# Order of the weight unpacking in the first phase of a fused attention and MLP kernel

## The chip, the core and the metric
The kernel runs on one core of a Trainium2 chip, as one launch. The metric is the device time of that launch in microseconds. The host only lays arrays out; nothing is computed there.

## The reference
Sixteen batches of 256 tokens with 256 features are normalised (layer norm), and an attention and a gated MLP both read the normalised tokens. Their results are added to the input. The MLP has 2048 hidden units, and its three weight matrices are packed: an integer holds two 4-bit codes of a 16-entry table, and each block of 32 input features has a scale.

```python
low = W_packed & 15
high = W_packed >> 4 & 15
vals = NVFP4_LUT[idx]
vals = vals.reshape(N, K // block, block) * scales[:, :, None]
gate = jnp.einsum('th,nh->tn', xt, Wg)
up = jnp.einsum('th,nh->tn', xt, Wu)
gelu = jnp.tanh(0.7978845608028654 * (gate + 0.044715 * gate ** 3)) * gate * 0.5 + gate * 0.5
out = jnp.einsum('tn,hn->th', gelu * up, Wd)
```

The attention has 16 heads of 16, a latent of 64 for keys and values, and a causal window of 128 tokens with 16 tokens that stay visible.

## The kernel before
Each engine's program is written out by hand, in one Python function for each engine. All of them walk the same 260 slots: `slot(n)` says what the engine does in slot n, and semaphores tie the engines together. One slot is one MLP step: 128 hidden units against the 256 tokens of one batch. There are 16 steps for each of 16 batches, 256 in all. The engines run their slots in order and never reorder, so the place of a line in `slot` decides what an instruction stands behind.

Numbers are kept as pairs of 16-bit pieces, an upper one (`_hi`) and the rest (`_lo`), and a product takes three matrix products: upper by upper, upper by lower, lower by upper.

- **TensorE.** `gate_up(n)` makes the gate and the up half of one step in one of three PSUM banks `gu`: 12 matrix products of 128x256, six for each half. `down(n - 4)`, six products, sums a step of four slots back into `acc` (batch 1 of the first two: into `r_ps`). Now and then a slot has products for the attention in bank `m`. `gate_up(n)` waits until VectorE's `gated(n - 3)` has emptied its bank.
- **ScalarE.** `gelus(n)` (L521) turns the gate half into `chain`; `intermediate_hi(n - 2)` (L537) makes the upper piece `i_hi` of a finished step; `weights_hi(c)` (L444) makes the upper pieces `w_hi` of a weight chunk.
- **VectorE.** `gated(n - 2)` (L773) multiplies `chain` by the up half into `inter`. It is what frees a `gu` bank.
- **GpSimd.** `intermediate_lo(n - 3)` (L371) makes the lower piece `i_lo`, for which `down` waits. It also has the two last steps of the layer norm, `inverse_deviation` (L355) and `norm_tokens` (L362).

**The first phase** is slots 0 to 31. In it the first two batches run side by side (the table `STEP`), so that a chunk of weights, 256 hidden units, lasts four slots. There are eight chunks, and VectorE unpacks them while the MLP steps run. I call four slots with one chunk a stage. Chunk c takes four VectorE calls: `shifted(c)` (L608, two instructions: codes to `moved`), `valued(c)` (L617: `value`), `scaled(c)` (L629: `wf`, values by scales), and, after ScalarE's `weights_hi(c)`, `weights_lo(c)` (L639: `w_lo`). `moved` and `value` have one buffer, `wf` has two. In a stage with slots 4k to 4k+3 the chunk is c = k + 2: `shifted` in the first slot, `valued` in the second, `scaled` in the third, `weights_lo` last in the fourth. Chunks 0 and 1 are unpacked ahead of slot 0. For chunks 0 to 2 the scales are spread over the partitions by TensorE (`spread_scales`, L895, into `so`); from chunk 3 on they come by DMA (`sc`). SP loads chunk c once `scaled(c - 3)` is done.

Two more things stand ahead of slot 0. GpSimd zeroes `v_pad`, 2048 words in each of 128 partitions (L433), between the two first batches' normalisations. VectorE makes the lower piece of the tokens, `tokens_lo` (L634, `xT_lo`), for batch 0, and for batch 1 in slot 1; `gate_up(2)` is the first step of batch 1 and waits for it.

From slot 32 on the attention's heads run beside the MLP steps, and no weights are unpacked.

Of the kernel before, what the change touches and what calls it, by code (L numbers as in the profile page):

```python
# [30 lines left out]
B, S, D = 16, 256, 256  # L31
# [81 lines left out]
def layer(nc, x, wq, wkv, wk, wv, wo, packed, scales, out):  # L113
    ctx = ExitStack()
    with ctx:
# [235 lines left out]
        def _(pool):  # L351
# [80 lines left out]
            norm_tokens(0, 1)  # L432
            nc.gpsimd.memset(v_pad[:, :, :, :, :, :].rearrange("p c a t h d -> p (c a t h d)").bitcast(F32), 0.0).then_inc(padded, 1)  # L433
            inverse_deviation(1)
# [7 lines left out]
        def _(act):  # L442
# [96 lines left out]
            def slot(n):  # L539
# [18 lines left out]
                if 2 * STEPS < n <= STEPS * B:  # L558
                    tanhs(n - 1)
                if n < 2 * STEPS:  # L560
                    gelus(n)
                elif n < STEPS * B:
                    squares(n)
# [4 lines left out]
                for h in heads[1:]:  # L568
                    exponentials(h)
                    pieces_hi(h)  # L570
                if n % 4 == 2 and n // 4 + 2 < CHUNKS:
                    weights_hi(n // 4 + 2)
                if n == 4:
# [23 lines left out]
        def _(dve):  # L597
# [184 lines left out]
            def slot(n):  # L782
# [5 lines left out]
                if c < CHUNKS:  # L788
                    if n % 4 == 0:
                        shifted(c)  # L790
                    if n % 4 == 1:
                        valued(c)
                    if n % 4 == 2:
                        scaled(c)
                for h in heads[:1]:
                    maximum(h, 0)
# [45 lines left out]
                if 2 * STEPS + 2 <= n < STEPS * B + 2:  # L842
                    intermediate_hi(n - 2)

            stats(0)
            moments(0)
# [8 lines left out]
            valued(1)  # L855
            scaled(1)
            dve.wait_ge(const_ready, 4)
            for n in range(SLOTS):
# [5 lines left out]
        def _(pe):  # L864
# [85 lines left out]
            def gate_up(n):  # L950
                b, i = STEP[n]
                if i == 0:
                    pe.wait_ge(x_split, b + 1)
                if b < 2:
                    pe.wait_ge(w_ready, i // 2 + 1)
                if n > 2:
                    pe.wait_ge(inter_done, n - 2)
                cols = slice(P * (i % 2), P * (i % 2) + P)
                for which in (GATE, UPW):
                    op = product(gu[n % 3][:, S * which:S * which + S],  # L960
                                 [p for t in range(KT) for p in
                                  pieces((w_hi[:, i // 2, t, which, cols], w_lo[:, i // 2, t, which, cols]), xT(b, t))])
                op.then_inc(gu_done, 1)
# [138 lines left out]
```

## Time and profile before

| what | us |
|---|---|
| time, median of 3 runs | 731.25 (729.74 to 731.37) |
| the profiled execution | 731.46 |
| its span in the trace | 729.7 |
| TensorE busy | 696.7 (95%) |
| VectorE busy | 612.0 (84%) |
| ScalarE busy | 592.3 (81%) |
| GpSimd busy | 472.6 (65%) |

The profile names the engines PE (TensorE; PEld is its weight load), DVE (VectorE), ACT (ScalarE), POOL (GpSimd) and SP (the engine that issues the DMAs). A line number is that of the kernel before, and of helpers it is the helper's: all matrix products have L868, all upper pieces L444. A tile's name without its buffer number tells the work: `gu` is a gate and up product, `moved` a shift of codes. The span is the time between the first and the last instruction in the trace.

### The profile page before, as it was taken

Reading aid. Unit: us, or ns where it says so; the run is one execution under the profiler, and the core shown is the slowest. Engines: PE = TensorE matmul, PEld = TensorE weight load, DVE = VectorE, ACT = ScalarE, POOL = GpSimd, SP = SyncE. Lnnn points to the kernel's source line nnn. Section 1 sums busy time; section 2 is a strip of 40 time slices with the busy share of each in tenths; the row PEclk is TensorE's granted clock in tenths of the full one; section 3 lists DMA queues with packets and bytes.
Section 4 is the critical chain, followed back from the end, with each engine's and each line's share of the span. In section 5 each row is a group of like instructions: output and inputs, shape, how many; then the busy total and the mean of one; then the engine's idle time right before and its main releaser. Section 6 shows DMA issues by size and latency. Waiting matters only on the chain.

```text
span 729.7 us, 21738 instructions
## 1 busy us (share of the span) xinstructions
PE 696.7 (95%) x7404; PEld 589.1 (81%) x7404; DVE 612.0 (84%) x2252; ACT 592.3 (81%) x1938; POOL 472.6 (65%) x606
## 2 busy tenths in 40 slices
PE   4888999999999999999999999999999999999997
PEld 2677888878788888888888878888888887878886
DVE  7888479788979888888888897888888979888875
ACT  4544588888989898988898889888898988888962
POOL 5356457675766667676767676766676766666753
PEclk9999999999999999999999999999999999999999
DMA  5420429675866776797659676978577957787460
GB/s 176 133 86 16 146 49 227 132 172 113 203 132 157 158 174 132 139 180 180 146 117 218 116 171 143 178 157 175 117 178 121 207 113 166 133 174 145 88 117 15
DMA packets 247177, 103.97 MB, mean 142 GB/s; under 512 B 203780, under 2 KB 241156, under 8 KB 247068
## 3 DMA queue, kind: packets, MB, share of 16 engines
q1 hardware_dynamic: 247068, 102.60, 66.1%
q8 instruction: 59, 0.97, 0.5%
q14 instruction: 50, 0.41, 0.2%
HBM read 31.27 MB, written 20.97 MB: 72 GB/s over the span
## 4 chain that ended last, share of the span: by engine, by line
PE 65%; DVE 18%; issue 8%; ACT 4%; POOL 3%; DMA 1%; DVEq 0%; SPq 0%; POOLq 0%; ACTq 0%
PE gu L868 30%; PE acc L868 15%; PE so L868 5%; PE m L868 5%; PE so L1008 4%; PE r_ps L868 3%; DVE chain L760 3%; DVE probs L747 3%; DVE inter L773 2%; DVE i_hi L780 2%; DVE chain L754 2%; POOL p_pieces L378 2%; ACT probs L508 1%; DVE moved L608 1%; ACT w_hi L444 1%
## 5 line engine op out<-in xcount | busy, mean ns | idle before, releaser
L371 POOL TENSOR_TENSOR i_lo<-inter,i_hi 128x256 f16<-128x256 f32 x256 | 183.8, 718 | 237.9 <-DVE i_hi L780 194.8
L868 PE MATMUL gu<-xT_hi,w_hi 128*128 128x256 f16 x1024 | 280.5, 274 | 12.1 <-DVE inter L773 8.2
L508 ACT ACTIVATE probs<-probs,nmax 128x128 f32<-128x128 f32 (+1 forms) x512 | 230.0, 450 | 63.2 <-DVE nmax L747 60.1
L868 PE MATMUL gu<-xT_lo,w_hi 128*128 128x256 f16 x1024 | 280.0, 273 | 0.0
L868 PE MATMUL gu<-xT_hi,w_lo 128*128 128x256 f16 x1024 | 280.0, 273 | 0.0
L747 DVE CUSTOM_DVE_ANT_0 probs<-so,mask 128x128 f32<-128x128 f32 (+1 forms) x512 | 176.9, 351 | 74.4 <-PE so L868 64.5
L378 POOL TENSOR_TENSOR p_pieces<-probs,p_pieces 128x384 f16<-128x384 f32 x256 | 233.8, 915 | 5.4 <-ACT p_pieces L444 2.1
L444 ACT ACTIVATE p_pieces<-probs 128x384 f16<-128x384 f32 x256 | 131.4, 513 | 3.9 <-ACT probs L508 0.4
L868 PE MATMUL acc<-w_hi,i_hi 128*128 128x256 f16 x480 | 130.9, 273 | 1.3 <-POOL i_lo L371 0.9
L868 PE MATMUL acc<-w_lo,i_hi 128*128 128x256 f16 x480 | 130.8, 273 | 0.0
L868 PE MATMUL acc<-w_hi,i_lo 128*128 128x256 f16 x480 | 130.8, 273 | 0.0
L868 PEld LDWEIGHTS gu<-xT_hi,w_hi 128*128 128x128 f16 x1024 | 100.3, 98 | 32.2 <-issue 11.3
L868 PEld LDWEIGHTS gu<-xT_hi,w_lo 128*128 128x128 f16 x1024 | 100.5, 98 | 12.0
L868 PEld LDWEIGHTS gu<-xT_lo,w_hi 128*128 128x128 f16 x1024 | 100.5, 98 | 11.0
L773 DVE SCALAR_TENSOR_TENSOR inter<-chain,gu 128x256 f32<-128x256 f32 x256 | 105.1, 412 | 2.1 <-ACT chain L521 1.9
L508 ACT ACTIVATION_READ_ACCUMULATOR probs<-probs,nmax 128x1 f32 x512 | 96.5, 188 | 0.0
L754 DVE SCALAR_TENSOR_TENSOR chain<-chain,gu 128x256 f32<-128x256 f32 x224 | 93.0, 415 | 3.1 <-ACT chain L525 3.0
L780 DVE CAST i_hi<-inter 128x256 f16<-128x256 f32 x224 | 85.5, 381 | 10.2 <-DVE inter L773 0.5
L760 DVE SCALAR_TENSOR_TENSOR chain<-chain,gu 128x256 f32<-128x256 f32 x224 | 93.0, 415 | 1.0 <-ACT chain L530 0.5
L530 ACT ACTIVATE chain<-chain 128x256 f32<-128x256 f32 x224 | 90.0, 402 | 3.6 <-DVE chain L754 3.5
L868 PE MATMUL so<-k_stack,q_stack 128*128 128x128 f16 (+1 forms) x512 | 84.8, 247 | 8.1 <-DVE nmax L747 7.3
L525 ACT ACTIVATE chain<-gu 128x256 f32<-128x256 f32 x224 | 81.3, 363 | 6.7 <-PE gu L868 6.7
(93 smaller groups left out, 949.9 us busy)
## 6 DMA issues: line engine op xcount, KB each, us to landing
q_rows<-q_pieces SPq DMA_DIRECT2D x16, 512.0 KB, 3.5
k_rows<-k_pieces SPq DMA_DIRECT2D x32, 256.0 KB, 3.4
q_stack<-q_rows SPq DMA_DIRECT2D x16, 512.0 KB, 4.4
k_stack<-k_rows SPq DMA_DIRECT2D x32, 256.0 KB, 4.1
x_in<-x SPq DMA_DIRECT2D x16, 256.0 KB, 3.4
x_res<-x SPq DMA_DIRECT2D x16, 256.0 KB, 4.3
out<-o_sb SPq DMA_DIRECT2D x15, 256.0 KB, 3.0
pk<-packed SPq DMA_DIRECT2D x8, 384.0 KB, 4.6
```

Of the source, the lines that this page charges most:

```text
L371: nc.gpsimd.tensor_tensor(i_lo[:, n % 4, :], inter[:, n % 3, :], i_hi[:, n % 4, :], ALU.subtract).then_inc(i_split, 1)
L378: nc.gpsimd.tensor_tensor(pair[:, 3 * P:], probs[:, h % PROBS, :], pair[:, 0:3 * P], ALU.subtract).then_inc(p_split, 1)
L444: nc.scalar.activation(dst, src, ACT.Copy, scale=scale).then_inc(done, 1)
L508: op = nc.scalar.activation(probs[:, h % PROBS, c0:c1], probs[:, h % PROBS, c0:c1], ACT.Exp, bias=nmax[:, h % 4, t:t + 1], scale=-1.0, acc ...
L525: nc.scalar.activation(chain[:, n % 3, :], gu[n % 3][:, 0:S], ACT.Square, scale=GELU_CUBE ** 0.5 * MLP_DOWN).then_inc(sq_done, 1)
L530: nc.scalar.activation(chain[:, n % 3, :], chain[:, n % 3, :], ACT.Tanh, scale=GELU_SLOPE * MLP_DOWN).then_inc(th_done, 1)
L747: nc.vector.tensor_tensor_reduce(out=probs[:, h % PROBS, c0:c1], in0=sc_ps[:, c0:c1], in1=mask[:, c0:c1], scale=-1.0 / HD ** 0.5, scalar=3 ...
L754: nc.vector.scalar_tensor_tensor(out=chain[:, n % 3, :], in0=chain[:, n % 3, :], scalar=1.0, in1=gu[n % 3][:, 0:S], op0=ALU.add, op1=ALU.m ...
L760: nc.vector.scalar_tensor_tensor(out=chain[:, n % 3, :], in0=chain[:, n % 3, :], scalar=1.0, in1=gu[n % 3][:, 0:S], op0=ALU.add, op1=ALU.m ...
L773: nc.vector.scalar_tensor_tensor(out=inter[:, n % 3, :], in0=chain[:, n % 3, :], scalar=scale, in1=gu[n % 3][:, S:2 * S], op0=ALU.mult, op ...
L780: nc.vector.tensor_copy(i_hi[:, n % 4, :], inter[:, n % 3, :]).then_inc(i_hi_done, 1)
L868: op = nc.tensor.matmul(out_, w, moving, start=begin and j == 0, stop=end and j == len(terms) - 1, skip_group_check=loose)
```

## The change
Four edits, all in the first phase, though the last of them applies to every slot's product.

1. VectorE's `shifted(c + 1)` takes the third slot of a stage, `valued(c)` moves to the first and `scaled(c)` to the second. `shifted(2)` stands ahead of slot 0.
2. ScalarE's `weights_hi(c)` stands ahead of `gelus(n)` in its slot instead of after `intermediate_hi(n - 2)`.
3. `gate_up` takes the eight products with `w_hi` first and the four with `w_lo` last, over both halves, and waits for `w_hi` ahead of the first and for `w_lo` ahead of the ninth. Only the first product of the bank starts a sum.
4. `v_pad` is zeroed by VectorE as its first instruction, and no longer by GpSimd.

```diff
-            nc.gpsimd.memset(v_pad[:, :, :, :, :, :].rearrange("p c a t h d -> p (c a t h d)").bitcast(F32), 0.0).then_inc(padded, 1)
@@ ScalarE slot
+                if n % 4 == 2 and n // 4 + 2 < CHUNKS:
+                    weights_hi(n // 4 + 2)
                 if n < 2 * STEPS:
                     gelus(n)
@@
-                if n % 4 == 2 and n // 4 + 2 < CHUNKS:
-                    weights_hi(n // 4 + 2)
@@ VectorE slot
                     if n % 4 == 0:
-                        shifted(c)
+                        valued(c)
                     if n % 4 == 1:
-                        valued(c)
-                    if n % 4 == 2:
                         scaled(c)
+                    if n % 4 == 2 and c + 1 < CHUNKS:
+                        shifted(c + 1)
@@ VectorE ahead of slot 0
+            nc.vector.memset(v_pad[:, :, :, :, :, :].rearrange("p c a t h d -> p (c a t h d)").bitcast(F32), 0.0).then_inc(padded, 1)
             stats(0)
@@
             valued(1)
             scaled(1)
+            shifted(2)
@@ TensorE gate_up
-                    pe.wait_ge(w_ready, i // 2 + 1)
+                    pe.wait_ge(w_hi_done, i // 2 + 1)
@@
+                for which in (GATE, UPW):
+                    product(gu[n % 3][:, S * which:S * which + S],
+                            [(w_hi[:, i // 2, t, which, cols], x_piece) for t in range(KT) for x_piece in xT(b, t)],
+                            begin=which == GATE, end=False, loose=True)
+                if b < 2:
+                    pe.wait_ge(w_ready, i // 2 + 1)
                 for which in (GATE, UPW):
                     op = product(gu[n % 3][:, S * which:S * which + S],
-                                 [p for t in range(KT) for p in
-                                  pieces((w_hi[:, i // 2, t, which, cols], w_lo[:, i // 2, t, which, cols]), xT(b, t))])
+                                 [(w_lo[:, i // 2, t, which, cols], xT(b, t)[0]) for t in range(KT)],
+                                 begin=False, end=True, loose=True)
```

VectorE, one stage from the end of slot 11 to slot 15, where chunk 5 is unpacked; `inter` is `gated`. Before:

```order
L639 TENSOR_TENSOR w_lo<-wf,w_hi 128x1536 [waits w_hi_done]
L608 TENSOR_SCALAR moved<-pk 128x768 [waits value_ready,pk_loaded5]
L608 TENSOR_SCALAR moved<-pk 128x768
L773 SCALAR_TENSOR_TENSOR inter<-chain,gu 128x256 [waits gelu_first,i_split]
L658 BN_AGGR mv<-bn 128x2 [waits xn_ready,bn_done]
L658 BN_AGGR mv<-bn 128x2
L661 TENSOR_SCALAR nm<-mv 128x2 [waits aggr_done]
L662 TENSOR_SCALAR ve<-mv 128x2
L617 TENSOR_SCALAR value<-moved 128x1536 [waits decode,w_float4]
L773 SCALAR_TENSOR_TENSOR inter<-chain,gu 128x256 [waits gelu_first,i_split]
L629 SCALAR_TENSOR_TENSOR wf<-value,sc 128x1536 [waits value_ready,w_ready]
L773 SCALAR_TENSOR_TENSOR inter<-chain,gu 128x256 [waits gelu_first,i_split] x2
```

After, from the end of slot 11 to slot 15:

```order
L638 TENSOR_TENSOR w_lo<-wf,w_hi 128x1536 [waits w_hi_done]
L616 TENSOR_SCALAR value<-moved 128x1536 [waits decode,w_float4]
L772 SCALAR_TENSOR_TENSOR inter<-chain,gu 128x256 [waits gelu_first,i_split]
L657 BN_AGGR mv<-bn 128x2 [waits xn_ready,bn_done]
L657 BN_AGGR mv<-bn 128x2
L660 TENSOR_SCALAR nm<-mv 128x2 [waits aggr_done]
L661 TENSOR_SCALAR ve<-mv 128x2
L628 SCALAR_TENSOR_TENSOR wf<-value,sc 128x1536 [waits value_ready,w_ready]
L772 SCALAR_TENSOR_TENSOR inter<-chain,gu 128x256 [waits gelu_first,i_split]
L607 TENSOR_SCALAR moved<-pk 128x768 [waits value_ready,pk_loaded6]
L607 TENSOR_SCALAR moved<-pk 128x768
L772 SCALAR_TENSOR_TENSOR inter<-chain,gu 128x256 [waits gelu_first,i_split] x2
```

The two shifts of a chunk stood between the lower weight pieces and the next `gated`; now the value stands there, which has one instruction, and the shifts stand behind `scaled` and one `gated` and prepare the next chunk.

VectorE, the last instructions ahead of slot 0 and slots 0 to 3. Before:

```order
L629 SCALAR_TENSOR_TENSOR wf<-value,so 128x1536 [waits sc_spread,value_ready]
L608 TENSOR_SCALAR moved<-pk 128x768 [waits value_ready,pk_loaded2,const_ready]
L608 TENSOR_SCALAR moved<-pk 128x768
L639 TENSOR_TENSOR w_lo<-wf,w_hi 128x1536 [waits w_hi_done]
L617 TENSOR_SCALAR value<-moved 128x1536 [waits decode,w_float1]
L634 SCALAR_TENSOR_TENSOR xT_lo<-m,xT_hi 128x512 [waits x_hi_done]
L629 SCALAR_TENSOR_TENSOR wf<-value,so 128x1536 [waits sc_spread,value_ready,w_ready]
L773 SCALAR_TENSOR_TENSOR inter<-chain,gu 128x256 [waits gelu_first] x2
L639 TENSOR_TENSOR w_lo<-wf,w_hi 128x1536 [waits w_hi_done]
```

After:

```order
L628 SCALAR_TENSOR_TENSOR wf<-value,so 128x1536 [waits sc_spread,value_ready]
L607 TENSOR_SCALAR moved<-pk 128x768 [waits value_ready,pk_loaded2]
L607 TENSOR_SCALAR moved<-pk 128x768
L616 TENSOR_SCALAR value<-moved 128x1536 [waits decode,w_float1,const_ready]
L638 TENSOR_TENSOR w_lo<-wf,w_hi 128x1536 [waits w_hi_done]
L628 SCALAR_TENSOR_TENSOR wf<-value,so 128x1536 [waits sc_spread,value_ready,w_ready]
L633 SCALAR_TENSOR_TENSOR xT_lo<-m,xT_hi 128x512 [waits x_hi_done]
L607 TENSOR_SCALAR moved<-pk 128x768 [waits value_ready,pk_loaded3]
L607 TENSOR_SCALAR moved<-pk 128x768
L772 SCALAR_TENSOR_TENSOR inter<-chain,gu 128x256 [waits gelu_first] x2
L638 TENSOR_TENSOR w_lo<-wf,w_hi 128x1536 [waits w_hi_done]
```

Chunk 2's value moved up ahead of chunk 1's lower pieces, and its scaling now stands ahead of the lower piece of batch 1's tokens, where it stood behind it.

ScalarE, slots 5 to 7; `chain` is the gelu of a slot. Before:

```order
L444 ACTIVATE aw_hi<-aw 128x512 [waits aw_loaded1]
L521 ACTIVATE chain<-gu 128x256 [waits gu_done]
L537 ACTIVATE i_hi<-inter 128x256 [waits inter_done,down_done]
L444 ACTIVATE w_hi<-wf 128x1536 [waits w_float3]
L521 ACTIVATE chain<-gu 128x256 [waits gu_done]
L537 ACTIVATE i_hi<-inter 128x256 [waits inter_done,down_done]
```

After:

```order
L443 ACTIVATE aw_hi<-aw 128x512 [waits aw_loaded1]
L443 ACTIVATE w_hi<-wf 128x1536 [waits w_float3]
L520 ACTIVATE chain<-gu 128x256 [waits gu_done]
L536 ACTIVATE i_hi<-inter 128x256 [waits inter_done,down_done]
L520 ACTIVATE chain<-gu 128x256 [waits gu_done]
L536 ACTIVATE i_hi<-inter 128x256 [waits inter_done,down_done]
```

The upper pieces of chunk 3 stood behind the gelu and the upper piece of slot 6 and now stand ahead of both.

## Rows read from the trace of the kernel before

**Rows 1.** Busy time in windows; us: window, length, then busy by engine, clock, DMA

```profile
50.00:60.00 10.00, 8.71 (x77) 7.39 (x78) 8.35 (x15) 4.83 (x11) 8.25 (x7) 1.00 0.08 27
80.00:90.00 10.00, 10.00 (x94) 9.01 (x92) 3.65 (x13) 4.09 (x12) 4.82 (x9) 1.00 0.64 186
```

**Rows 2.** Waits, first 100 us: engine, line, releaser, total us, times, longest

```profile
PE gu L868 <- DVE inter L773: 6.9, 6, 1.9
```

**Rows 3.** Chain that ended last, first 110 us, in order: start us, us, what

```profile
50.28 1.47 PE gu L868 x12
...
54.44 1.38 ACT w_hi L444
...
56.02 1.50 issue
57.52 1.97 DVE moved L608 x2
59.49 0.34 DVE inter L773
...
59.96 1.47 PE gu L868 x12
...
70.18 1.47 PE gu L868 x12
...
77.33 1.31 PE gu L868 x12
78.64 0.66 PE acc L868 x6
...
89.55 0.48 PE m L903 x4
```

**Rows 4.** Timeline ahead of slot 0: start us, us, engine, line, what, idle before

```profile
3.69 0.75 DVE L650 BATCH_NORM_STATS2 bn<-x_in 128x6 f32<-128x256 f32 x2 [3.69 <-DMA x_in<-x]
...
7.42 2.87 DVE L617 TENSOR_SCALAR value<-moved 128x1536 uint16<-128x1536 uint16 x1
7.68 1.80 POOL L433 MEMSET v_pad<- 128x2048 f32 x1
...
14.74 1.75 DVE L639 TENSOR_TENSOR w_lo<-wf,w_hi 128x1536 f16<-128x1536 f32 x1
...
16.41 0.95 DVE L617 TENSOR_SCALAR value<-moved 128x1536 uint16<-128x1536 uint16 x1
...
16.64 0.37 PE L868 MATMUL gu<-xT_hi,w_hi 128*128 128x256 f16 x1 [1.52 <-DVE w_lo L639]
```

**Rows 5.** Timeline, slots 1 to 5

```profile
19.07 1.02 DVE L608 TENSOR_SCALAR moved<-pk 128x768 int32<-128x768 int32 x2
...
22.06 1.55 PE L895 MATMUL so<-sc,spread 24*128 24x512 f32 x4
...
23.25 0.68 DVE L634 SCALAR_TENSOR_TENSOR xT_lo<-m,xT_hi 128x512 f16<-128x512 f32 x1
23.85 1.74 DVE L629 SCALAR_TENSOR_TENSOR wf<-value,so 128x1536 f32<-128x1536 f16 x1
...
23.99 0.28 PE L868 MATMUL gu<-xT_hi,w_hi 128*128 128x256 f16 x1 [0.38 <-DVE xT_lo L634]
...
31.43 0.27 PE L868 MATMUL gu<-xT_hi,w_hi 128*128 128x256 f16 x1 [1.92 <-DVE inter L773]
...
32.50 1.00 DVE L634 SCALAR_TENSOR_TENSOR aw_lo<-aw,aw_hi 128x768 f16<-128x768 f32 x1
```

**Rows 6.** Timeline of VectorE, slots 10 to 12

```profile
42.04 1.89 DVE L629 SCALAR_TENSOR_TENSOR wf<-value,sc 128x1536 f32<-128x1536 f16 x1
...
48.30 1.50 DVE L608 TENSOR_SCALAR moved<-pk 128x768 int32<-128x768 int32 x2
```

**Rows 7.** Timeline of GpSimd, the same stretch

```profile
45.30 0.67 POOL L371 TENSOR_TENSOR i_lo<-inter,i_hi 128x256 f16<-128x256 f32 x1 [0.84 <-ACT i_hi L537]
47.27 1.65 POOL L371 TENSOR_TENSOR i_lo<-inter,i_hi 128x256 f16<-128x256 f32 x1 [1.29 <-ACT i_hi L537]
```

## The prediction, made before the result was known
> **What bounds the kernel now.** I read the busy time by windows first. At 50 to 60 us TensorE is busy 8.71 of 10 us, VectorE 8.35; at 80 to 90 us TensorE is busy all 10 [rows 1]. So something is to be had only in the first phase up to some 72 us. The waits say what: TensorE waits six times for VectorE's `gated`, 6.9 us in all [rows 2]. The chain of waits then shows one stage as a loop [rows 3]: `gate_up(13)` starts at 50.28; ScalarE gets to the upper weight pieces at 54.44, behind the gelu and the upper piece of slot 14; the lower pieces take VectorE until 57.52; the two shifts, 1.97; `gated`, 0.34; and `gate_up(17)` starts at 59.96. That is 9.68 us for four slots of which TensorE needs 1.31 + 0.66 each (1.965 from the pitch of 0.109 a product), 7.86. So each stage lasts as long as this loop, and both of the edits in the loop are on the path.
>
> From `gate_up(5)` at 31.43 [rows 5] to `gate_up(21)` at 70.18 [rows 3] are 38.75 us. TensorE's work there is 16 slots of 1.965, one transposition of 0.48 [rows 3] and two sets of six products for the attention at 0.66, together 33.2. The idle rest is 5.5 us. What comes after slot 21 follows TensorE's work up to slot 32, so a shift of `gate_up(21)` is carried to the end, and I take the end to move by exactly that.
>
> **Ahead of slot 5.** The first value takes 2.87 us from 7.42, a later one 0.95; GpSimd's zeroing of `v_pad` runs from 7.68 to 9.48 beside it [rows 4]. With the zeroing gone the first value ends at about 8.7 (0.95 and 0.3 for the rest of a GpSimd normalisation), 1.6 us sooner, and VectorE's row of work moves with it.
> In what follows an instruction on VectorE counts from its start to the next one's, 0.08 less than its row: value 0.87, lower pieces 1.67, scaling 1.67, shifts 0.94, `gated` 0.34 [rows 3 to 5]. The lower pieces of chunk 0 start at 14.74 - 1.6 = 13.1. Behind them: value and scaling of chunk 1 until 17.4, then shifts, value, lower pieces until 20.9, scaling of chunk 2 until 22.55, and only now the lower piece of batch 1's tokens, 0.6, which stood ahead of the scaling before [rows 5]. `gate_up(2)` starts at about 23.4 instead of 23.99: the 1.67 that it now stands behind take the 1.6 back, the shift that went elsewhere leaves 0.6. Then shifts 0.94, two `gated` 0.68, lower pieces 1.67, value 0.87, `gated` 0.34, 0.14 to TensorE and one collision with GpSimd of 0.48 (below): `gate_up(5)` at 28.4, 3.0 sooner.
> The zeroing itself is put where VectorE waits until 3.69 for the tokens [rows 4]. Its nearest row is GpSimd's 1.80: from about 0.7 it ends at 2.5, hidden. The other bound is zero. If it ran beyond 3.69, the rest would delay the first normalisation; a length of 3.6, twice the row, would cost at most 0.6.
> The Trainium skill, "VectorE: DVE Perf Modes", section "Zero memsets can be issued as uint32 (trn2)", gives a memset one cycle per element; for 2048 words at 0.96 GHz that is an estimate of 2.13 us, an end at 2.85, and the same sum.
>
> **What takes the place of the loop.** With the upper pieces ahead of the gelu, and scaled a slot earlier, ScalarE has done them when VectorE comes to the lower ones: the wait of about 1.5 us [rows 3] goes. The gelu behind them is some 0.2 later, but TensorE needs that slot's `gated` only two slots on. With value in place of shifts behind the lower pieces, `gated` comes 0.5 to 1 sooner. What is late next is VectorE itself, with no gap left: scaling 1.67, shifts 0.94, lower pieces 1.67, value 0.87, four `gated` 1.36, in all 6.5 a stage against TensorE's 7.86. That alone would leave TensorE the bound.
> But GpSimd's subtraction `i_lo`, four a stage, collides with it. Alone it takes 0.67, beside the lower pieces 1.65 [rows 7]; the shifts behind take 1.50 instead of 1.02 [rows 5, 6], so 0.48 is VectorE's price where its next instruction is one that collides. Where a `gated`, which does not, stands between, 0.34 of it is covered and 0.14 is left: the scaling takes 1.89 instead of 1.74 [rows 5, 6]. Before, the wait for ScalarE hid half of these; now none is hidden. Stage by stage, from one `gate_up` to the next:
> Slots 5 to 9: 6.5, the attention's lower pieces 0.92 [rows 5] and, for two thirds of the columns, an estimate of 0.7; collisions 0.48 twice and 0.14 three times. Together 9.55; before 9.6.
> Slots 9 to 13: 6.5, a layer norm's statistics 0.67 [rows 4], collisions 1.2. Together 8.35; before 9.2.
> Slots 13 to 17: TensorE 7.86 and 0.48; beside it GpSimd has three further steps, for the normalisation, for which the transposition waits, and VectorE is late for one `gated`. I take 1.3 for both, two further subtractions' worth: 9.65; before 9.7.
> Slots 17 to 21: TensorE's 7.86 and 1.32, 9.2, with slack on VectorE; before 10.2.
> The sum is 28.4 + 9.55 + 8.35 + 9.65 + 9.2 = 65.15 for `gate_up(21)`, before 70.18: 5.0 us. Of this 3.0 are from ahead of slot 5.
> The split of the products: only `gate_up(0)` gains by it, its eight upper products running while the lower pieces are made; `gate_up(2)` hangs on VectorE, so this is 0 at the end. Later it costs what changing between the two halves costs, three times in a slot instead of once. Twelve products with one change last 1.31, six with none 0.66 [rows 3]: zero as taken, 0.01 at most by the rounding, which over 512 further changes would be 5.1.
> The profiled execution took 731.46, 0.2 over the median; both move alike, so I forecast 731.25 - 5.0 = 726.3.
>
> **Rivals.**
> Full exclusion. The Trainium skill, "SBUF — State Buffer", section "Who interferes with whom", says that VectorE and GpSimd share a pair of ports under a lock and the second to come fully blocks. As a mechanism here: each subtraction costs VectorE its whole 0.65, and the order of arrival can put it ahead of each large instruction. That adds up to 1.0 in each of slots 5 to 9 and 9 to 13, and 0.5 to what stands ahead of slot 5. The gain falls to 2.5: 728.7. For it speaks the first value, which ends 0.8 after the zeroing ends; against it the 1.97 for shifts with two subtractions [rows 3], where full exclusion gives 0.94 + 1.3.
> Light collisions. If they cost no more a stage than the rows show now (0.48 and 0.14), the stages last 8.8, 7.9, 8.9 and 9.2, and the gain is 7.0: 724.3. Without any, TensorE's 33.2 from 28.4 on gives 61.6, a gain of 8.5 and 722.8.
> No change. TensorE's spreading of chunk 2's scales, 1.55 behind `gate_up(1)` [rows 5], now stands ahead of the scaling that stands ahead of the tokens. Should it end 2 us after VectorE is ready, `gate_up(2)` and all behind it lose that, and with dear collisions the time stays within 0.3%: about 730.
> Slower. The new order of products costs in each of 256 slots. From 10 ns a change the gain is eaten, from 14 ns the kernel is slower by over 0.3%, and at 25 ns, a quarter of a product, it takes 12.8 - 5.0 more: 739. Against it is that products follow at one pitch wherever a bank changes [rows 3].
>
> **How the numbers follow.** Forecast (a gain of 3.8 to 6) 0.45; full exclusion 0.20; light collisions 0.20; none at all 0.05; no change 0.06; slower 0.04. The range must hold 8 in 10: 723.0, between light and none, to 729.0, the far side of full exclusion. A difference of 0.3%, 2.2 us, is about what a measurement of this kernel can tell from no change. The gain is more than that in the forecast, both lighter cases and two thirds of full exclusion: 0.84; less in the rest of that and in no change, 0.11; slower 0.05.
>
> **What would show it.** The first value should take about 1.3 and `gate_up(5)` should start at 28 to 29. In the stages VectorE should no longer wait for the upper weight pieces, and TensorE's waits for `gated` should be short and many. Longer shifts, values and lower pieces than before would show the collisions; stages of 7.9 would refute them. The slots after 32 should last what they did, and twelve products 1.31: if they last longer, the order of products is to blame. I am wrong if something after slot 32 answers to the start.

## The result, and the profile after

| | us |
|---|---|
| before, median of 6 runs | 731.38 (729.74 to 731.48) |
| after, median of 6 runs | 727.89 (727.17 to 728.12) |
| ratio, with its 95% interval | 0.9955 (0.9942 to 0.9968) |
| span of the profiled execution before, after | 729.7, 726.3 |

The change makes the kernel 3.5 us faster, 0.45%. Forecast were 5.0 us and 726.3. The time lies in the range, but two steps of the sum missed, in opposite directions, and a third gave 0.7 us away after the first phase. The executions of the kernel before fall into two groups 1.6 us apart (here one at 729.74 and five from 731.25 to 731.48; of 14 in a later batch six from 729.65 to 730.22 and eight from 731.10 to 731.83); why is open, the trace shown is of the upper group, and between the lowest execution of each kernel the gain is 2.6 us.

All three misses were found in the trace by one table: the start of `gate_up(n)` in slots 2, 5, 9, 13, 17, 21 and 32, read from the timeline of TensorE.

| slot | before | forecast | after | stage before | stage forecast | stage after |
|---|---|---|---|---|---|---|
| 2 | 23.99 | 23.4 | 23.43 | | | |
| 5 | 31.43 | 28.4 | 30.54 | 7.44 | 5.0 | 7.11 |
| 9 | 41.06 | 37.95 | 38.67 | 9.63 | 9.55 | 8.13 |
| 13 | 50.28 | 46.3 | 46.70 | 9.22 | 8.35 | 8.03 |
| 17 | 59.96 | 55.95 | 56.73 | 9.68 | 9.65 | 10.03 |
| 21 | 70.18 | 65.15 | 66.09 | 10.22 | 9.2 | 9.36 |
| 32 | 94.62 | | 90.53 | 24.44 | | 24.44 |

(Us from the span's start; a stage is the time since the row above.) At slot 21 the kernel is 4.1 us ahead, at slot 32 still, and at the end 3.3 (before rounding, the spans are 729.67 and 726.33).

The busy time by windows, first 20 to 30, 50 to 60 and 80 to 90 us, as in [rows 1] (after the busy times stand the granted clock as a share of full speed, the share of the DMA engines and GB/s):

```profile
20.00:30.00 10.00, 7.45 (x42) 5.16 (x41) 9.98 (x12) 2.86 (x5) 1.52 (x2) 0.66 0.66 196
50.00:60.00 10.00, 8.89 (x81) 7.77 (x79) 8.34 (x12) 5.04 (x11) 7.62 (x7) 1.00 0.11 27
80.00:90.00 10.00, 10.00 (x94) 9.00 (x92) 2.89 (x7) 4.04 (x11) 4.80 (x8) 1.00 0.26 77
```

The last window is full in both kernels. The first has a granted clock of 0.66. In windows of 2 us it is seen where:

```profile
20.00:22.00 2.00, 0.87 (x4) 0.23 (x2) 2.00 (x2) 0.00 (x0) 0.00 (x0) 0.95 0.72 180
22.00:24.00 2.00, 0.57 (x3) 0.43 (x4) 2.00 (x4) 1.20 (x1) 0.00 (x0) 0.50 0.92 270
24.00:26.00 2.00, 2.00 (x12) 1.40 (x10) 2.00 (x4) 0.28 (x1) 0.00 (x0) 0.50 0.95 321
26.00:28.00 2.00, 2.00 (x11) 1.44 (x10) 2.00 (x4) 0.69 (x2) 1.02 (x1) 0.50 0.55 171
28.00:30.00 2.00, 2.00 (x18) 1.67 (x17) 1.98 (x2) 0.69 (x2) 0.50 (x2) 0.85 0.13 36
```

TensorE is busy 0.87 and 0.57 of 2 us in the first two, and the clock falls within that gap: the 0.95 of the first window puts the fall at some 21.8 us, 0.9 after the spreading of the scales has ended at 20.87, and the 0.85 of the last puts the rise at 28.6. Between them it stands at 0.50 of full speed, 1.2 of 2.4 GHz. `gate_up(2)` and `(3)` take 2.5 us each, `(4)`, mostly behind the rise, 1.36. In the kernel before the view has 1.00 in all of these windows. At the start of both kernels the view says 1.00 too, although the products follow each other at 0.213 us instead of 0.109, before up to 21.3 us and after up to 18.4; so there the pitch of the products tells the clock, and not the view. The waits of TensorE and the one of VectorE that the edits went for, in the first 100 us, beside [rows 2]:

```profile
PE gu L869 <- DVE xT_lo L633: 2.6, 1, 2.6
...
PE m L904 <- POOL xn L362: 1.6, 2, 1.1
...
DVE w_lo L638 <- ACT w_hi L443: 0.5, 2, 0.4
...
PE gu L869 <- DVE inter L772: 0.2, 1, 0.2
```

TensorE's waits for `gated` are down from 6.9 us to 0.2, and VectorE hardly waits for ScalarE's upper weight pieces. That isn't what the prediction gave as its sign (waits for `gated` that are "short and many"): from slot 5 to slot 13 TensorE itself is nearly the bound here. In their place are one wait for the lower piece of batch 1's tokens, 2.6 us, and GpSimd's normalisation, 1.6. The chain of waits, beside [rows 3]:

```profile
23.43 6.62 PE gu L869 x36
30.05 0.66 PE acc L869 x6
...
43.20 3.41 POOL i_lo L371 x2
...
51.29 2.84 POOL xn L362
...
54.18 0.75 PE m L904 x4
54.92 1.31 PE gu L869 x12
...
66.09 1.47 PE gu L869 x12
```

The first row is `gate_up(2)` to `(4)`: 36 products in 6.62 us, where three times the 1.31 that [rows 3] have for 12 would be 3.93. The chain no longer goes through ScalarE and VectorE in each stage; between 43 and 54 us it runs through GpSimd, whose second normalisation step takes 2.84 us there and makes TensorE's transposition (54.18) late. The timeline of VectorE, rows that answer to [rows 4 to 6]:

```profile
1.21 1.76 DVE L844 MEMSET v_pad<- 128x2048 f32 x1 [1.21 <-PEq L1105]
3.75 0.75 DVE L649 BATCH_NORM_STATS2 bn<-x_in 128x6 f32<-128x256 f32 x2 [0.77 <-DMA x_in<-x]
...
7.42 1.12 DVE L616 TENSOR_SCALAR value<-moved 128x1536 uint16<-128x1536 uint16 x1
...
22.68 0.68 DVE L633 SCALAR_TENSOR_TENSOR xT_lo<-m,xT_hi 128x512 f16<-128x512 f32 x1
...
31.53 0.96 DVE L633 SCALAR_TENSOR_TENSOR aw_lo<-aw,aw_hi 128x768 f16<-128x768 f32 x1 [1.56 <-ACT aw_hi L443]
...
36.77 1.42 DVE L616 TENSOR_SCALAR value<-moved 128x1536 uint16<-128x1536 uint16 x1
...
38.44 1.89 DVE L628 SCALAR_TENSOR_TENSOR wf<-value,sc 128x1536 f32<-128x1536 f16 x1
```

The zeroing takes 1.76 us and ends before the tokens land. The first value takes 1.12 instead of 2.87. The value behind the lower pieces now takes 1.42 instead of 0.95: the collision went from the shifts to it. At 31.53 VectorE waits 1.56 us for ScalarE's pieces of the attention's weights, in a stage in which the prediction left it no gap.

### The profile page after: what moved, and what is told of

It reads as the page before. It is cut to its first block, busy times and chain, and to the rows that moved or that the text cites. A ratio compares the mean times of both kernels' runs of the same rounds, so it can differ in the third digit from the quotient of the medians.

```text
span 726.3 us, 21738 instructions
## 1 busy us (share of the span) xinstructions
PE 699.3 (96%) x7404; PEld 590.4 (81%) x7404; DVE 612.2 (84%) x2253; ACT 592.4 (82%) x1938; POOL 471.0 (65%) x605
## 4 chain that ended last, share of the span: by engine, by line
PE 68%; DVE 16%; issue 7%; POOL 5%; ACT 3%; DMA 1%; DVEq 0%; SPq 0%; POOLq 0%; ACTq 0%
PE gu L869 31%; PE acc L869 16%; PE so L869 5%; PE m L869 5%; PE so L1016 4%; PE r_ps L869 4%; DVE chain L759 3%; DVE probs L746 3%; DVE i_hi L779 2%; POOL i_lo L371 2%; DVE chain L753 2%; DVE inter L772 2%; POOL p_pieces L378 2%; ACT probs L507 1%; PE m L904 1%
## 5 line engine op out<-in xcount | busy, mean ns | idle before, releaser
L869 PE MATMUL gu<-xT_hi,w_hi 128*128 128x256 f16 x1024 | 240.7, 275 | 6.0 <-DVE xT_lo L633 2.6
L869 PE MATMUL gu<-xT_lo,w_hi 128*128 128x256 f16 x1024 | 240.0, 275 | 0.0
L869 PE MATMUL gu<-xT_hi,w_lo 128*128 128x256 f16 x1024 | 155.0, 274 | 0.0
```

The lines of the kernel that those rows point to most:

```text
L869: op = nc.tensor.matmul(out_, w, moving, start=begin and j == 0, stop=end and j == len(terms) - 1, skip_group_check=loose)
```

## The experiments

All times are medians; before was 731.4, 731.1 and 731.3 in the three batches of runs, and the interval of each ratio is about 0.0015 to either side, 1.1 us. A difference between two kernels of less than that is not told by their medians alone. The starts of `gate_up` in the profiled execution are more exact: after slot 32 they agree between kernels to 0.04 us slot by slot, but for five slots, which the tenth experiment names. They stand for one execution each.

### 1. The tokens ahead of the scaling

```diff
                     if n % 4 == 0:
                         valued(c)
+                    if n == 1:
+                        tokens_lo(1)
                     if n % 4 == 1:
                         scaled(c)
...
-                    if b > 0 and n == TOKENS[b] + 1:
+                    if b > 1 and n == TOKENS[b] + 1:
                         tokens_lo(b)
```

> The changed kernel with one move on VectorE: the lower piece of batch 1's tokens stands ahead of chunk 2's scaling again, so gate_up(2) waits about 1.1 us instead of 2.6. Theory (the long wait let TensorE's clock fall to 1.2 GHz, and gate_up(2) to (4) ran at a pitch of 0.213 us): gate_up(2) starts at 21.8 instead of 23.4, its products keep 0.109, gate_up(5) starts at about 28 instead of 30.5, now bound by VectorE; with collisions at 0.48 and 0.14 slots 5 to 9 last some 9.4 instead of 8.1 and the end moves by 1 us, with light ones they last 8.3 and it moves by 2 to 2.5. Rival (the clock falls there whatever TensorE does, or gate_up is slow for its new order): gate_up(2) to (4) keep the pitch of 0.213 and gate_up(5) starts at 29 or later, the end moves by less than 1.5 us.

727.21 us. `gate_up(2)` starts at 21.88, (5) at 28.61, (9) at 38.07, (21) at 65.34, and the clock is 1.00 throughout. The wait ahead of `gate_up(2)` is 1.68 us, not 1.1. In this execution the clock stays, so the new order of the products isn't slow by itself, and slots 5 to 9 last 9.46. That is the forecast's 9.55, collisions included. The end moves by 0.7, not by 1. The shorter wait doesn't keep the clock up each time: the mean granted clock of the four executions is 1.000, 1.000, 0.997 and 0.997. The two lower ones took 727.15 and 727.18 us, the others 727.32 and 727.25, so there a fall cost nothing that shows.

### 2. TensorE kept busy through the wait

```diff
                 if n == 1:
                     spread_scales(2)
+                    for k in range(24):
+                        nc.tensor.matmul(r_ps[:, 0:S], w_hi[:, 0, 0, GATE, 0:P], xT_hi[:, 0, 0, :],
+                                         start=True, stop=True, skip_group_check=True)
```

> The changed kernel with 24 products more on TensorE behind the spreading of chunk 2's scales, into a bank that nothing reads then; they fill the wait of 2.6 us ahead of gate_up(2), which still starts at 23.4 to 23.6. Theory: the clock stays at 2.4 GHz, gate_up(2) to (4) last 1.31 each, and gate_up(5) starts at 28.0 to 28.2 instead of 30.5. Rival (the slow products come from somewhere else than the wait): gate_up(5) stays at 30.5. What of the 2.4 us is left at the end says what VectorE takes back in slots 5 to 9: by the forecast 1.2, if collisions are light nothing.

726.98 us: 24 products more, and a shorter time. `gate_up(2)` starts at 23.64, 0.2 later than after the change, and `gate_up(5)` at 28.65, 1.9 sooner. The windows:

```profile
22.00:24.00 2.00, 2.00 (x21) 1.72 (x19) 2.00 (x4) 1.00 (x1) 0.00 (x0) 1.00 0.73 203
24.00:26.00 2.00, 2.00 (x21) 1.70 (x19) 2.00 (x5) 1.18 (x3) 0.08 (x1) 1.00 1.06 345
26.00:28.00 2.00, 2.00 (x21) 1.80 (x19) 2.00 (x2) 0.89 (x3) 2.00 (x2) 1.00 0.59 196
```

The clock is 1.00 where it was 0.50. This is the plainest proof that the slow products came from the wait ahead of them: nothing else was changed, and VectorE got there within 0.2 us of the same time. It isn't one lucky execution either: the mean granted clock is 0.999 to 1.000 in all four, and in the six of the changed kernel it is 0.994 four times (727.83 to 728.12 us) and 0.998 twice (727.17 and 727.78). Slots 5 to 9 take 9.45, and at slot 21 0.72 of the 1.9 are left.

### 3. Short subtractions on GpSimd

In the first 32 steps only 8 columns of the lower piece `i_lo` are computed; the others are zero, so this part of the product is left out.

```diff
+                w = 8 if n < 2 * STEPS else S
-                nc.gpsimd.tensor_tensor(i_lo[:, n % 4, :], inter[:, n % 3, :], i_hi[:, n % 4, :],
+                nc.gpsimd.tensor_tensor(i_lo[:, n % 4, 0:w], inter[:, n % 3, 0:w], i_hi[:, n % 4, 0:w],
                                         ALU.subtract).then_inc(i_split, 1)
```

> The changed kernel with GpSimd's subtraction i_lo cut to 8 of 256 columns in the first 32 steps (the other columns of the lower piece are left zero there), which takes nearly all of GpSimd's collisions with VectorE away. Slots 2 to 5 stay slow, as they hang on the clock. Collision theory: VectorE's value behind lower pieces falls from 1.42 to 0.95, its scaling from 1.89 to 1.75, slots 9 to 13 last 7.9 (now 8.0), slots 13 to 17 fall from 10.0 to about 9, the end moves by 1 to 1.3 us. If the exclusion were what holds the phase: slots 5 to 17 would each last 7.9 or 8.3 and the end would move by 2. If collisions cost nothing on the path: no move.

725.38 us, 2.5 less than after the change. The stages from slot 5 on: 7.86, 7.86, 8.33, 9.17. These are TensorE's work to 0.02 us (7.86, 7.86, 7.86 + 0.48, 7.86 + 1.32). VectorE's value behind the lower pieces, and GpSimd's short subtraction beside them:

```profile
35.91 0.96 DVE L621 TENSOR_SCALAR value<-moved 128x1536 uint16<-128x1536 uint16 x1
```

```profile
34.86 1.19 POOL L373 TENSOR_TENSOR i_lo<-inter,i_hi 128x8 f16<-128x8 f32 x1 [2.26 <-ACT i_hi L541]
...
40.25 0.20 POOL L373 TENSOR_TENSOR i_lo<-inter,i_hi 128x8 f16<-128x8 f32 x1 [1.33 <-ACT i_hi L541]
```

The value is back at 0.96. The short subtraction takes 0.20 alone and 1.19 beside the lower pieces (34.24 to 35.9): GpSimd is held up until VectorE is done, small as its own instruction is. My first theory had 1 to 1.3 us at the end; the case that I had beside it, the exclusion as what holds the whole phase, had stages of 7.9 and 8.3 and 2 us, and it is the one that came. GpSimd's subtractions are on the path, mostly in slots 13 to 17: 1.7 of the 2.75 us at slot 21. The edit also shortens GpSimd's own work, though (0.67 to 0.20 us each), which lets its normalisation come sooner. So the 2.5 us are the worth of both together, and what VectorE's delays alone are worth is not shown.

### 4. The zeroing given back to GpSimd

```diff
-            nc.vector.memset(v_pad[:, :, :, :, :, :].rearrange("p c a t h d -> p (c a t h d)").bitcast(F32), 0.0).then_inc(padded, 1)
...
             norm_tokens(0, 1)
+            nc.gpsimd.memset(v_pad[:, :, :, :, :, :].rearrange("p c a t h d -> p (c a t h d)").bitcast(F32), 0.0).then_inc(padded, 1)
```

> The changed kernel with the zeroing of v_pad given back to GpSimd between the two normalisations. The prediction's step: the first value takes 2.87 again instead of 1.12, gate_up(0) starts 1.6 later, and so do gate_up(2) and (5) and the end: 1.6 us slower. Rival: later slack (the wait for the tokens, VectorE's wait for ScalarE in slot 5) takes it up and the end moves by less than 0.5.

728.26 us. Up to slot 2 all is 1.8 later (`gate_up(2)` at 25.21), at slot 5 and at slot 21 0.9 (31.47 and 67.00), and at the end nearly nothing: the rival, but not by the slack that it named. Ahead of slot 5 the clock gives 0.9 back: the wait is longer, 3.17 us, but the windows of 2 us have 1.00 from 22, 0.93 from 24, 0.50 from 26 and 0.71 from 28, so that it stood low for 3.4 us instead of 6.8, and slots 2 to 5 last 6.26 instead of 7.11. And this kernel, like before, doesn't lose the 0.7 after slot 32. As the clock differs, the experiment doesn't give the price of the zeroing alone.

### 5 to 7. One edit undone at a time

The fifth experiment puts VectorE's calls back:

```diff
-                        valued(c)
+                        shifted(c)
...
-                        scaled(c)
+                        valued(c)
-                    if n % 4 == 2 and c + 1 < CHUNKS:
-                        shifted(c + 1)
+                    if n % 4 == 2:
+                        scaled(c)
...
-            shifted(2)
```

> The changed kernel with VectorE's order of before (shifts, value, scaling in the first three slots of a stage), the other three edits kept. Batch 1's tokens then stand ahead of chunk 2's scaling, gate_up(2) starts at 22.3 and the clock stays up, gate_up(5) at 29 (30.5 changed). In the stages VectorE has the shifts between lower pieces and gated again and waits 0.7 us for ScalarE: each stage of slots 5 to 13 lasts about 8.6 to 9 instead of 8.1. Theory: the order is worth 0.6 to 0.9 a stage and the end comes 1 us later than in the changed kernel, 728.5 to 729.5. Rival (the order of ScalarE alone breaks the loop): stages of 8.1, an end that is 1 us sooner than in the changed kernel thanks to the clock.

729.4 us, 1.5 more. The end is in the range that I gave, but the clock didn't stay up: behind a wait of 1.21 us `gate_up(2)` at 22.04 found it at 0.50. `gate_up(5)` is at 29.32, and the stages last 9.40, 8.54, 12.22 and 9.43. (9) is reached at the same time as after the change, the loss is in slots 9 to 17. The 12.22 is dearer than the kernel usually is: the profiled execution took 730.87 us, 1.5 over the median, and in it the clock fell a second time, behind TensorE's wait of 1.94 us for the transposition:

```profile
54.00:56.00 2.00, 0.74 (x6) 0.72 (x7) 1.27 (x4) 0.00 (x0) 2.00 (x3) 1.00 0.00 0
56.00:58.00 2.00, 2.00 (x13) 1.39 (x11) 1.33 (x2) 0.60 (x1) 0.47 (x1) 0.51 0.48 131
58.00:60.00 2.00, 2.00 (x13) 1.49 (x12) 2.00 (x3) 0.69 (x2) 0.80 (x1) 0.63 0.01 4
```

The shares put it at 0.50 for some 3.4 us, which at half speed is an estimate of 1.7 us for a TensorE that is busy all the time. Of the ten executions, two have a mean clock of 0.995, this one and one of 730.93 us; the eight others have 0.997 to 1.000 and took 729.07 to 729.77 us. The shifts behind the lower pieces:

```profile
43.14 1.76 DVE L638 TENSOR_TENSOR w_lo<-wf,w_hi 128x1536 f16<-128x1536 f32 x1 [0.22 <-ACT w_hi L443]
44.82 1.97 DVE L607 TENSOR_SCALAR moved<-pk 128x768 int32<-128x768 int32 x2
46.71 0.41 DVE L772 SCALAR_TENSOR_TENSOR inter<-chain,gu 128x256 f32<-128x256 f32 x1
```

The sixth puts ScalarE's upper pieces back behind gelu and i_hi:

```diff
-                if n % 4 == 2 and n // 4 + 2 < CHUNKS:
-                    weights_hi(n // 4 + 2)
                 if n < 2 * STEPS:
                     gelus(n)
...
+                if n % 4 == 2 and n // 4 + 2 < CHUNKS:
+                    weights_hi(n // 4 + 2)
```

> The changed kernel with ScalarE's upper weight pieces behind gelu and i_hi again, the other three edits kept. Scaling still comes a slot earlier, so VectorE reaches the lower pieces only when the upper ones are just done: stages of 8.0 to 8.3, next to no loss there. In slot 2, where gate_up(2) is slow, they are 3 us later: gate_up(5) at 31.0 instead of 30.5. Theory (this edit is worth next to nothing once the order on VectorE is changed): the end within 0.7 us of the changed kernel. Rival (it is the edit that breaks the loop, as the prediction put it for both together): stages of 9 and more, an end 2 to 3 us later.

733.67 us: 5.8 more than after the change, and slower than before, with a ratio of 1.0044 (1.0029 to 1.0058). My expectation was wrong, the rival right, and the loss is twice what the rival had. `gate_up(5)` starts at 33.08, 2.5 later than after the change, and the stages last 10.1, 9.2, 9.6 and 10.6, those of before or up to 0.5 longer. VectorE's waits for ScalarE are back:

```profile
29.50 1.76 DVE L638 TENSOR_TENSOR w_lo<-wf,w_hi 128x1536 f16<-128x1536 f32 x1 [3.33 <-ACT w_hi L443]
...
39.61 1.76 DVE L638 TENSOR_TENSOR w_lo<-wf,w_hi 128x1536 f16<-128x1536 f32 x1 [0.99 <-ACT w_hi L443]
...
48.79 1.76 DVE L638 TENSOR_TENSOR w_lo<-wf,w_hi 128x1536 f16<-128x1536 f32 x1 [1.33 <-ACT w_hi L443]
...
58.39 1.76 DVE L638 TENSOR_TENSOR w_lo<-wf,w_hi 128x1536 f16<-128x1536 f32 x1 [2.01 <-ACT w_hi L443]
```

With the products and the zeroing as they are after the change, the order of VectorE without that of ScalarE is thus worse than the kernel before. Both undone together, with those two kept, was not run.

The seventh puts `gate_up`'s twelve products and its single wait for `w_lo` back:

```diff
-                    pe.wait_ge(w_hi_done, i // 2 + 1)
+                    pe.wait_ge(w_ready, i // 2 + 1)
...
-                    product(gu[n % 3][:, S * which:S * which + S],
-                            [(w_hi[:, i // 2, t, which, cols], x_piece) for t in range(KT) for x_piece in xT(b, t)],
-                            begin=which == GATE, end=False, loose=True)
...
+                                 [p for t in range(KT) for p in
+                                  pieces((w_hi[:, i // 2, t, which, cols], w_lo[:, i // 2, t, which, cols]), xT(b, t))])
```

> The changed kernel with gate_up's products in the order of before and its wait for w_lo ahead of all, the other three edits kept. The prediction's step: nothing at the end. Rival, from the trace of the changed kernel: there the spreading of chunk 2's scales ends at 20.9, only 0.15 before VectorE needs it, so that gate_up(0) beginning at 14.8 instead of 13.3 delays scaling, tokens and gate_up(2) by 1 us and gate_up(5) to 31.3; the end comes 0.3 to 1 us later. After slot 32 twelve products last 1.31 in both.

727.95 us against 727.89: nothing, as the prediction had it. `gate_up(0)` starts 1.55 later (14.85), `gate_up(2)` 0.16 later (23.59). Here the clock fell only as `gate_up(2)` ended, at some 24.8 us (1.00 in the window of 22 to 24 us, 0.69 in the next), and stood low for 3.4 us, so `gate_up(5)` came 0.7 sooner (29.85), and the next stage gave that back: `gate_up(21)` at 65.97, 0.1 sooner. From slot 32 on the two kernels run in step, so the new order costs nothing in the 224 steps behind that either.

### 8. The zeroing early on GpSimd

```diff
-            nc.vector.memset(v_pad[:, :, :, :, :, :].rearrange("p c a t h d -> p (c a t h d)").bitcast(F32), 0.0).then_inc(padded, 1)
...
+            nc.gpsimd.memset(v_pad[:, :, :, :, :, :].rearrange("p c a t h d -> p (c a t h d)").bitcast(F32), 0.0).then_inc(padded, 1)
             inverse_deviation(0)
```

with the tokens ahead of the scaling as in the first experiment.

> The kernel with the tokens ahead of chunk 2's scaling (as in the first experiment), and the zeroing of v_pad on GpSimd again, but ahead of its first normalisation, where it waits for VectorE from 3.2 to 5.1 us. Up to slot 32 it should be what the first experiment was (gate_up(32) at 89.8). Theory: the 0.7 us that the changed kernel and the first three experiments lose against before in five slots between 54 and 180, as idle time of VectorE between two instructions, come from VectorE's program being one instruction longer (the fourth experiment, with the zeroing on GpSimd, doesn't lose them); here they stay away, and the time is 726.5. Rival (they come from the time at which slot 32 starts): they are lost here too, and the time is 727.2.

726.40 us, and the theory's case: `gate_up(32)` at 89.58, 5.04 ahead of before, and 5.10 ahead at slot 232. The first experiment was 4.84 ahead at slot 32 and 4.13 at slot 232.

### 9. A further version

On top of the eighth:

```diff
-                    if n == TOKENS[b] - 2:
+                    if n == TOKENS[b] - 2 - (b == 2):
                         inverse_deviation(b)
...
-                if n == 5:
+                if n == 17:
                     weights_of_attention(0, 0, A_WK)
-                if n == 6:
+                if n == 21:
                     weights_of_attention(1, A_WK, A_WO)
```

and the calls that go with them (`norm_tokens`, `stats`, `moments` for batch 2, and ScalarE's two pieces in slots 16 and 20).

> The kernel of the eighth experiment with two moves. Batch 2's layer norm (statistics and moments on VectorE, the two steps on GpSimd) comes one slot earlier, so that TensorE's transposition in slot 15 does not wait; and the pieces of the attention's weights, in slots 4 to 6 so far, are made in slots 16 and 17 and in slots 20 and 21, where VectorE has slack. Theory: slots 5 to 9 last 8.0 to 8.3 instead of 9.45, slots 13 to 17 last 8.4 to 8.9 instead of 10.0, slots 9 to 13 and 17 to 21 as before or 0.5 longer; the end comes 2 to 3 us sooner than in the eighth, at 723.5 to 724.4. Rival (in slots 13 to 17 the wait is GpSimd's turn behind VectorE's large instructions wherever the norm stands): slots 13 to 17 stay near 10 and the time at 725.

724.71 us, ratio to before 0.9917 (0.9903 to 0.9931): the fastest complete kernel. The stages last 8.04, 7.86, 9.68 and 9.36. The first two are as expected. Slots 13 to 17 are not: 9.68 instead of 8.9 at most. The transposition no longer waits there; now TensorE and VectorE wait for GpSimd's subtractions, which stand behind the normalisation. So that stage is held by GpSimd's turn, as the rival said, though not to its full size. The time of 724.71, 1.7 under the eighth, lies outside my 723.5 to 724.4 and is nearer to the rival's 725. The waits of 20 to 72 us:

```profile
PEld r_ps L871 <- POOL i_lo L371: 1.5, 2, 0.8
...
PE r_ps L871 <- POOL i_lo L371: 1.0, 2, 0.5
...
DVE inter L773 <- POOL i_lo L371: 0.8, 1, 0.8
```

### 10. One instruction more on VectorE

```diff
+            nc.vector.memset(spare[:, :], 0.0)
             stats(0)
```

on top of the eighth.

> The kernel of the eighth experiment with one instruction more on VectorE, as its first: a write of one word in each partition to a tile that nothing reads, done while VectorE waits for the tokens. Theory (the 0.7 us lost after slot 32 come from where VectorE's instructions stand in its program): up to slot 32 nothing changes, and then 0.6 to 0.7 us are lost in the five slots of the changed kernel, 54, 83, 169, 179 and 180; time 727.1. Rival (they came from the zeroing itself or its time): no loss, 726.4.

727.40 us, 1.0 over the eighth, with four executions from 727.10 to 727.95; the profiled one is the lowest, and its span is 0.7 over the eighth's (725.3 and 724.6). Those 0.7 are what follows; the rest of the 1.0 is not explained. Up to slot 54 the kernel is 0.04 ahead of the eighth; then it loses 0.14, 0.12, 0.23, 0.13 and 0.09 in slots 54, 83, 169, 179 and 180, together 0.71, the same five steps as after the change. Slot 54 in the timeline of VectorE, first in the eighth experiment, then here:

```profile
150.55 0.08 DVE L747 DVE_READ_ACCUMULATOR2_ANT nmax<- 128x1 f32 x1
150.55 0.41 DVE L760 SCALAR_TENSOR_TENSOR chain<-chain,gu 128x256 f32<-128x256 f32 x1
```

```profile
150.51 0.08 DVE L748 DVE_READ_ACCUMULATOR2_ANT nmax<- 128x1 f32 x1
150.64 0.42 DVE L761 SCALAR_TENSOR_TENSOR chain<-chain,gu 128x256 f32<-128x256 f32 x1
```

Between the reading of a maximum and the next instruction, which waits for nobody, VectorE is idle for 0.05 us. It is enough that its program has one instruction more at its start; what the zeroing did doesn't matter. All twelve kernels agree: the eight that have such an instruction (after, the first, second, third, fifth, sixth, seventh and tenth experiment) lose in these five steps and 0.7 us in all, wherever slot 32 starts, from 87.78 to 97.03 us; the four that have none (before, the fourth, eighth and ninth) don't. Why these five places is open.

## Why the prediction held, and where it did not

**What bounds the kernel, and the loop.** Right. The waits for `gated` went from 6.9 to 0.2 us (with the clock up, in the first experiment, to 2.9 in four waits, the longest 1.5), and with ScalarE's edit undone they (7.3 us) and about the stages of before came back. The prediction gave the loop's two edits one sum. Undone alone, ScalarE's costs 5.8 us and VectorE's 1.5; the two don't add up, as VectorE's without ScalarE's is a loss.

**Ahead of slot 5: 3.0 us forecast, 0.9 measured.** The times on VectorE were right: first value 1.12 (forecast 1.3), `gate_up(2)` at 23.43 (23.4). The step that failed is the next one, "`gate_up(5)` at 28.4". It added up VectorE's work from `gate_up(2)` on, took TensorE's products to fit in at 1.31 for twelve, and did not ask what the wait in front of them does to TensorE. `gate_up(1)` and the spreading of chunk 2's scales came 2.5 and 2.7 us sooner, `gate_up(2)` only 0.6, and in the gap of 2.6 us the clock fell to 1.2 GHz. It cost 1.9 us of the start of slot 5. The second experiment, with the gap filled, has (5) at 28.65. The forecast did have the cause in sight, the 1.67 us of scaling that tokens now stand behind, and counted it only as time on VectorE.

**Slots 5 to 9: 9.55 forecast, 8.13 measured.** This follows from the last. As `gate_up(5)` was late, VectorE was ahead, with time to wait 1.56 us for ScalarE. In the four profiled executions with the clock up (first, second, eighth and tenth experiment) the stage lasts 9.45 or 9.46. So the sum of this stage was sized well, and the clock's 1.9 us was mostly taken back here: 0.7 is what it costs in the end.

**Slots 9 to 13: 8.35 forecast, 8.03 measured**, 7.9 in the first two experiments. That is TensorE's own 7.86 to 0.03: VectorE and its collisions don't hold this stage, and the term of 1.2 for them was at least 0.3 to 0.5 too much. **Slots 13 to 17: 9.65 forecast, 10.03 measured.** The row that I lacked is GpSimd's second normalisation step, 2.84 us, held up behind the lower pieces and the value both. TensorE's wait for it is 1.1 us. 0.4 was missing of a term that was set at 1.3 by a guess from the subtractions. **Slots 17 to 21: 9.2 and 9.36.**

**"I take the end to move by exactly that."** Wrong by 0.7 us: 4.1 at slot 21 and at slot 32, 3.3 at the end. This is the prediction's own sign of being wrong, something after slot 32 that answers to the start, though not to its time. The tenth experiment shows that one more instruction at the start of VectorE's program, a zeroing or a write of one word, costs this. The change's fourth edit put one there. The same edit saved 1.8 us at the start, of which 0.9 reached slot 5, as the clock stood low for longer. At the end the two kernels differ by 0.4 by the medians, which is within the noise, and by 0.1 by the spans.

**The zeroing.** It ran from 1.21 to 2.97, hidden as forecast; I had 0.7 for its start. The Trainium skill's page "VectorE: DVE Perf Modes" ("Zero memsets can be issued as uint32 (trn2)") led to an estimate of 2.13 us; the trace has 1.76, and the measurement decides.

**The rivals.** Full exclusion (up to 10.55 and 9.35 for slots 5 to 9 and 9 to 13) and light collisions (8.8, 7.9, 8.9 and 9.2) stand against 9.46, 7.89, 10.02 and 9.36 with the clock up: light collisions have the second stage right, and neither has the others. The rule behind the first, in the Trainium skill's "SBUF — State Buffer" under "Who interferes with whom", agrees with the third experiment as far as GpSimd goes (0.20 us alone, 1.19 behind the lower pieces); on VectorE's side a collision costs 0.47 (value 1.42 against 0.95) and not the whole 0.67 of the subtraction. But 0.47 is just what a full subtraction takes over one of 8 columns (0.67 less 0.20), so VectorE may well be shut out for all of the part that grows with the columns. The rival had the size wrong; its mechanism is not refuted. The rival on the order of products is out: in the seventh experiment 224 steps keep step with the new order. The rival "no change" named the spreading of chunk 2's scales as late; it was early, and the harm came from that.

The two misses cancelled in part: 2.1 too little at slot 5, 1.4 too much in the stage behind it. They have one cause, which the prediction didn't see, so that they cancelled is luck: the range holds the time, but the 726.3 is nearer to the result than its steps deserve.

## What to carry to other kernels

When an edit lets an engine finish one group of work sooner and leaves the next where it was, the gap that opens is a cost of its own on TensorE: look at what the clock does in it and behind it. Filling it kept the clock up here; making it shorter did so in some executions only. An order of calls on one engine that anticipates another's (VectorE scaled early for ScalarE) can be worse than the old order without the other half, so the halves are to be timed apart. A hidden instruction at the start of a long program was not free here: on VectorE it cost 0.7 us hundreds of us later, and the same work early on GpSimd, which has more idle time, did not. So compare the starts of the steps up to the end, and not only where the edit is.

## What was not expected

- The clock. How long TensorE waits does not decide alone whether it falls. The waits ahead of `gate_up(2)`, in the fifth, ninth and first experiment and after the change:

```profile
22.04 0.39 PE L868 MATMUL gu<-xT_hi,w_hi 128*128 128x256 f16 x1 [1.21 <-DVE xT_lo L633]
21.82 0.28 PE L871 MATMUL gu<-xT_hi,w_hi 128*128 128x256 f16 x1 [0.71 <-DVE xT_lo L634]
21.88 0.28 PE L871 MATMUL gu<-xT_hi,w_hi 128*128 128x256 f16 x1 [1.68 <-DVE xT_lo L633]
23.43 0.40 PE L869 MATMUL gu<-xT_hi,w_hi 128*128 128x256 f16 x1 [2.55 <-DVE xT_lo L633]
```

  The clock was granted 0.50 around the first, the second and the last, and stayed at 1.00 around the third. In the ninth it was 0.55 from 22 to 24 us behind a wait of 0.7, `gate_up(5)` came 0.13 later than in the eighth, and the end shows nothing of it: four of its five executions have a mean clock of 1.000, and three of these took 724.69 to 724.71 us, the profiled one 724.74. In the seventh the clock fell some 3 us later than after the change, in a gap as long. What decides was not settled.
- Five places in the 224 steps behind slot 31 at which `gate_up` loses 0.09 to 0.23 us because VectorE's program has one instruction more at its start. What makes these places was not tried.
- A step of GpSimd's normalisation that began 0.5 us after VectorE's lower pieces got no turn until the value behind them was done as well (51.28 to 54.13). A subtraction in the same place did get its turn before the value in other stages. The order of the turns was not settled.
